# Attention and feed-forward merged into one block, with the feed-forward weights and first chunk prepared in the last attention steps

## The chip, the cores and the metric

The kernel runs on one core of one Trainium2 chip. The metric is the device time of one execution in microseconds; the median of three runs is given with the lowest and the highest.

## What is computed

A transformer block with modulation (adaLN), four sequences of 1024 tokens and width 256, all float32. `mod` gives six rows per sequence; `ga` and `gb` are gates kept at least 0.25 away from zero.

```python
h = _layernorm(x) * (1 + ca) + sa
cq, ckv = _gelu(h @ wq + bq), _gelu(h @ wkv + bkv)
q = _gelu(concat([cq @ wqc + bqc, rope(h @ wqr + bqr)]))        # 16 heads of 16
k = _gelu(concat([ckv @ wkc + bkc, rope(h @ wkr + bkr)]))
attn = softmax(causal(q @ k.T / 4)); out = attn @ (ckv @ wv + bv)
x = x + ga * (out @ wo + bo)
h = _layernorm(x) * (1 + cb) + sb
w, idx = top_k(sigmoid(h @ gate_weight.T), 2); w = 2.5 * w / w.sum()
y = shared(h) + sum over e of combine[:, e] * ((silu(h @ w_gate[e].T) * (h @ w_up[e].T)) @ w_down[e].T)
x = x + gb * y                                                  # 8 routed experts of 128, shared of 256
```

## The kernel before

`stage_a` does attention in 192 steps, twelve for each of sixteen groups of four heads: transposed scores, exponentials on ScalarE, and products with the values two steps later, while natural scores and their row maxima for sixteen steps ahead run on TensorE and VectorE. It stores the result to memory as `x1`, four sequences of two chunks of 512 tokens. `stage_b` is a second block with its own tensors: it loads the feed-forward weights, splits each into a high and a low float32r part (VectorE casts, GpSimd subtracts), and prepares the first chunk (normalise, transpose, router, ranks). Then each chunk passes through ten experts (two shared, eight routed): gate and up products, silu, weight, hidden tile split in two parts, and down products two experts later. A loop of three turns and a fourth written out cover the four sequences, two chunks each, and the next chunk's preparation is spread over the experts of the one before. The block boundary and the start of `stage_b` set the order around the change.

Of the kernel before, what the change touches and what calls it, by code (L numbers as in the profile page):

```python
# [23 lines left out]
P = 128  # L24
# [16 lines left out]
class Counter:  # L41

    def __init__(self, ctx, nc, name, per_turn):
        self.sem = ctx.enter_context(nc.semaphore(name))
        self.per_turn = per_turn

    def at(self, turn, k):

        return turn * self.per_turn + (max(k, 0) + 1)

    def before(self, turn, k):

        return turn * self.per_turn + (k + 1)


def start_counters(nc, counters):  # L60

    with nc.Block() as block:
        @block.sync
        def _(sp):
            for c in counters:
                sp.sem_inc(c.sem, 1)


# [13 lines left out]
TAIL = 12  # L82

# [78 lines left out]

def fill_order():

    act, dve = [], []
    for job in PREPARE:
        (act if job[0] in ("xt", "lat", "feat") else dve).append(job)
    for t in range(NSTEP + TAIL):
        for a in range(PAIRS):
            if t < NSTEP:  # L170
                act += [("st", t, 2 * a), ("st", t, 2 * a + 1)]
            if t + LEAD < NSTEP:
                dve.append(("nat", t + LEAD, a))
        if turn_max_at(t) is not None:
            dve.append(("tmax", turn_max_at(t)))
        if turn_out_at(t):
            dve.append(("turn", *turn_out_at(t)))
        for (c, f), at in OUT_T_AT.items():
            if finish_at(t, at) is not None:
                act.append(("out_t", finish_at(t, at), c, f))  # L180
# [17 lines left out]
def stage_a(nc, d, ident, gate_all, mod_all):  # L198
    with ExitStack() as ctx:
# [5 lines left out]
        w_lat = sb("w_lat", [P, 2, 2 * 64])  # L205
        w_qr, w_kr = sb("w_qr", [P, 2, DR]), sb("w_kr", [P, 2, DR])
        w_c = sb("w_c", [P, 2, P])
        w_v = sb("w_v", [P, E])
        w_o = sb("w_o", [P, 2, E])
        bias = sb("bias", [P, 5])  # L210
        cT, sT = sb("cT", [P, 2, B]), sb("sT", [P, 2, B])
        bv_row, bo_row = sb("bv_row", [P, E]), sb("bo_row", [P, E])
        cos_t, sin_t = sb("cos_t", [P, S]), sb("sin_t", [P, S])
# [3 lines left out]
        ones = sb("ones", [2, S])  # L217

        x = sb("x", [P, NT, E])
        out_nat = sb("out_nat", [P, NT, E])  # L220
        out_t = sb("out_t", [P, 2, S])
        probs = sb("probs", [P, PB, GH, BANK])
        v = sb("v", [P, B, NT, H, HD + 1])
        op_q, op_k = sb("op_q", [P, SLOTS, PAIRS, S], F32R), sb("op_k", [P, SLOTS, PAIRS, S], F32R)
        parts = sb("parts", [P, 2, 2, BANK])
        latent = sb("latent", [P, S])
        raw = sb("raw", [P, 2, BANK])
        out_raw = sb("out_raw", [P, BANK])
        inv_sum = sb("inv_sum", [P, CT, GH])
        stats, mean_var = sb("stats", [P, NT, 6]), sb("mean_var", [P, 2, NT, 2])  # L230
        rstd = sb("rstd", [P, 2, NT])
# [5 lines left out]

        x_hats = (x, out_nat)
# [34 lines left out]

        N_WLOAD = 9
# [3 lines left out]
        block = ctx.enter_context(nc.Block())  # L278

        @block.sync  # L280
        def _(sp):
# [11 lines left out]
            sp.dma_start(d["causal_sb"][:], d["causal"].rearrange("a p n -> p a n")).then_inc(causal_loaded, 16)  # L293
            sp.wait_ge(ones_set, 1)
            for base in (0, 64):
                sp.dma_start(op_k[base + ROWS:base + ROWS_M].bitcast(F32).rearrange("p a h s -> p (a h) s"),
                             ones[:].unsqueeze(1).broadcast_to([2, SLOTS * PAIRS, S])).then_inc(ones_loaded, 16)
# [53 lines left out]

            for t in range(NSTEP + TAIL):
# [12 lines left out]
                for half in range(2):  # L365
                    b = finish_at(t, PROJ_AT[2 * half + 1])
                    if b is not None:
                        store_x1(b, half)
            sp.wait_ge(x1_stored, 32 * B)

        @block.gpsimd
        def _(pool):
# [23 lines left out]
            nc.gpsimd.tensor_copy(causal[:], d["causal_sb"][:, 0, :]).then_inc(masks_set, 1)  # L396
            nc.gpsimd.tensor_copy(causal_t[:], d["causal_sb"][:, 1, :]).then_inc(masks_set, 1)
# [30 lines left out]

            pool.wait_ge(w_late, 32)
            pool.wait_ge(dve_done, DVE_NO["gate", B - 1] + 1)  # L430
            for t in range(NSTEP + TAIL):
# [3 lines left out]
                for q, at in PROJ_AT.items():  # L435
                    if finish_at(t, at) is not None:
                        add_projection(finish_at(t, at), q)

        @block.scalar
        def _(act):  # L440
# [95 lines left out]
            for t in range(NSTEP + TAIL):  # L536
# [5 lines left out]
                for (c, f), at in OUT_T_AT.items():  # L542
                    if finish_at(t, at) is not None:
                        evacuate_out(finish_at(t, at), c, f)

        @block.vector
        def _(dve):
# [169 lines left out]
            for t in range(NSTEP + TAIL):  # L717
# [3 lines left out]
                if turn_max_at(t) is not None:  # L721
                    max_to_rows(turn_max_at(t))
                if turn_out_at(t):
                    normalise(*turn_out_at(t))
                for q, at in PROJ_AT.items():
                    if finish_at(t, at) is not None:
                        gate_projection(finish_at(t, at), q)

        @block.tensor
        def _(pe):  # L730
# [119 lines left out]
            def scores_t(t, a):  # L850
# [4 lines left out]
                if s == 0 and a == 0:  # L855
                    pe.wait_ge(m_loaded[slot], N_MAX * (n // SLOTS + 1))
                    if n == 0:
                        pe.wait_ge(ones_loaded, 32)
# [86 lines left out]
            for t in range(NSTEP + TAIL):  # L945
# [9 lines left out]
                if turn_max_at(t) is not None:  # L955
                    transpose_max(turn_max_at(t))
                if turn_out_at(t):
                    turn_out(*turn_out_at(t))
                for (c, f), at in OUT_T_AT.items():
                    if finish_at(t, at) is not None:  # L960
                        transpose_out(finish_at(t, at), c, f)
# [3 lines left out]


def stage_b(nc, d, ident, gate_all, mod_all, out):
    with ExitStack() as ctx:
        sb = lambda n, s, t=F32: ctx.enter_context(nc.sbuf_tensor(n, s, t))
        sem = lambda n: ctx.enter_context(nc.semaphore(n))  # L970
        counters = []

        def cnt(name, per_turn):
            counters.append(Counter(ctx, nc, name, per_turn))
            return counters[-1]

        ps = ctx.enter_context(nc.psum_tensor("ps_ffn", [P, 8, BANK], F32))


        OUT_BANK, FRONT_BANK = 4, 6  # L980

        w_in = sb("w_in", [P, 2, 2, NF * 2 * HID], F32R)
        w_out = sb("w_out", [P, 2, NF * E], F32R)
        staged = sb("staged", [P, 4, 3, E])
        w_router = sb("w_router", [P, 2, NE])
        lower = sb("lower", [P, NE, NE])
        neg_half = sb("neg_half_b", [P, CT])
        x1 = sb("x1_b", [P, 2, CT, E])
        res = sb("res", [P, 2, CT, E])
        x_hat = sb("x_hat_b", [P, CT, E])  # L990
        h_t = sb("h_t", [P, 2, CH])
        h_parts = sb("h_parts", [P, 2, 2, 2, CH], F32R)
        stats, mean_var, rstd = sb("stats_b", [P, CT, 6]), sb("mean_var_b", [P, CT, 2]), sb("rstd_b", [P, CT])
        logits_t = sb("logits_t", [NE, CH])
        ex = sb("ex", [P, CT, NE])
        prob = sb("prob", [P, CT, NE])
        beats, ties = sb("beats", [P, CT, NE, NE]), sb("ties", [P, CT, NE, NE])
        rank = sb("rank", [P, CT, NE])
        combine = sb("combine", [P, CT, NE])
        total, inv = sb("total", [P, CT]), sb("inv", [P, CT])  # L1000
        combine_t = sb("combine_t", [NE, CH])
        share = sb("share", [P, 2, NE, CH])
        act_g = sb("act_g", [P, 3, CH])
        hidden = sb("hidden", [P, 2, CH])
        hid_parts = sb("hid_parts", [P, 3, 2, CH], F32R)
        scaled = sb("scaled", [P, 2, BANK])
        y = sb("y", [P, 2, CT, E])
        mod = sb("mod_b", [P, 2, 4, 2])
        gate = sb("gate_b", [P, 2, E])
        combine_d = nc.dram_tensor("combine_d", [2, NE, CH], F32, kind="Internal").ap()  # L1010

        raw_loaded = [sem(f"raw_loaded{i}") for i in range(4)]
        small_loaded = sem("small_loaded")
        w_hi, w_lo = sem("w_hi"), sem("w_lo")
        ticks = [sem(f"tick_b{i}") for i in range(3)]

        x1_loaded = [cnt(f"x1_loaded{i}", 16) for i in range(2)]
        res_loaded = [cnt(f"res_loaded_b{i}", 16) for i in range(2)]
        chain = cnt("chain_b", 2 * CHAIN)
        mod_ready = cnt("mod_ready_b", 2)  # L1020
        var_ready, rstd_ready, xhat_ready = cnt("var_ready_b", 2), cnt("rstd_ready_b", 2), cnt("xhat_ready_b", 2 * CT)
        xt_done, ht_ready = cnt("xt_done_b", 4), cnt("ht_ready_b", 4)
        h_hi, h_lo = cnt("h_hi", 2), cnt("h_lo", 2)
        logit_done, logit_ready = cnt("logit_done", 2), cnt("logit_ready", 2)
        logit_t_done, exp_ready = cnt("logit_t_done", 2), cnt("exp_ready", 2)
# [506 lines left out]
```

## Time and profile before

| | |
|---|---|
| time, median of 3 runs | 1308.92 us (1289.35 to 1314.68) |
| the profiled execution: time, span | 1286.2 us, 1284.2 us |
| TensorE busy | 1118.3 us, 87% of the span |
| VectorE busy | 725.2 us, 56% |
| ScalarE busy | 488.1 us, 38% |
| GpSimd busy | 348.5 us, 27% |
| gate and up products (L1407, 128x512) | 960, 242.9 us busy |
| down products (L1407, 128x256) | 960, 138.1 us busy |

The profile has the span in forty slices of 32 us; a digit is the busy share in tenths, and PEclk the granted TensorE clock in tenths. The handoff from attention to feed-forward lies at the two 4s in the row of PE.

```profile
PE   5735978999999999999999988448998998999997
PEclk9776875999999999999999996867999999999999
```

### The profile page before, as it was taken

What the parts mean: (1) busy time and instruction counts of PE and PEld (TensorE: products, weight loads), DVE (VectorE), ACT (ScalarE), POOL (GpSimd) and SP (SyncE); (2) the same over time, 40 slices, a digit from 0 to 9 for tenths busy, and PEclk for the clock granted to TensorE, in tenths of its full rate; (3) what the DMA queues carried; (4) which work ended last, traced back from release to release, by engine and by line L of the source; (5) the groups of instructions that cost most, each with busy time, mean ns of one, the idle gap of its engine ahead of it and who ended that gap; (6) DMA issues with size and microseconds to landing.
All of it is one profiled execution on the core that took longest, in us unless ns stands there. A gap on an engine that the chain in (4) does not pass through costs nothing. (4 is left out here: it accounts for less than half of the span.)

```text
span 1284.2 us, 18268 instructions
## 1 busy us (share of the span) xinstructions
PE 1118.3 (87%) x6796; PEld 648.1 (50%) x6796; DVE 725.2 (56%) x1156; ACT 488.1 (38%) x1013; POOL 348.5 (27%) x269
## 2 busy tenths in 40 slices
PE   5735978999999999999999988448998998999997
PEld 2313433444444444444444432226876877778786
DVE  5443667666666665676665640155655566555543
ACT  2123524666655555566655665100211211102110
POOL 1224531010012000110002000166554555554554
PEclk9776875999999999999999996867999999999999
DMA  6177421331134222142231000232203113032020
GB/s 227 63 166 182 178 92 74 58 65 37 28 67 100 51 52 49 37 83 51 51 67 51 2 2 1 73 117 99 96 20 115 66 49 115 0 115 82 17 100 17
DMA packets 54475, 93.63 MB, mean 73 GB/s; under 512 B 6820, under 2 KB 38180, under 8 KB 53380
## 3 DMA queue, kind: packets, MB, share of 16 engines
q1 hardware_dynamic: 51908, 90.90, 26.4%
q10 hardware_dynamic: 2496, 1.78, 0.4%
q8 instruction: 46, 0.75, 0.3%
q14 instruction: 25, 0.20, 0.1%
HBM read 66.70 MB, written 25.30 MB: 72 GB/s over the span
## 5 line engine op out<-in xcount | busy, mean ns | idle before, releaser
L641 DVE TENSOR_REDUCE top<-ps_attn 128x2 f32<-128x1024 f32 (+3 forms) x384 | 352.4, 955 | 154.3 <-PE ps_attn L840 113.2
L519 ACT ACTIVATE probs<-ps_attn 128x512 f32<-128x512 f32 (+3 forms) x768 | 337.7, 491 | 241.2 <-PE ps_attn L868 190.1
L1407 PE MATMUL ps_ffn<-h_parts,w_in 128*128 128x512 f32 x960 | 242.9, 403 | 4.5 <-DVE hidden L1299 4.4
L1407 PEld LDWEIGHTS ps_ffn<-h_parts,w_in 128*128 128x128 f32 x960 | 179.5, 193 | 44.7 <-DVE hidden L1299 5.8
L864 PE MATMUL ps_attn<-op_q,op_k 50*128 50x512 f32 (+3 forms) x768 | 170.2, 440 | 20.6 <-ACT probs L519 16.9
L836 PE MATMUL ps_attn<-op_k,op_q 48*128 48x512 f32 (+3 forms) x768 | 161.2, 436 | 13.7 <-DVE top L641 5.4
L1191 ACT ACTIVATE act_g<-ps_ffn 128x512 f32<-128x512 f32 x80 | 47.9, 599 | 320.0 <-PE ps_ffn L1407 320.0
L887 PE MATMUL ps_attn<-probs,v 128*17 128x512 f32 (+3 forms) x1536 | 166.3, 506 | 0.0
L426 POOL TENSOR_TENSOR x<-x,proj 128x512 f32<-128x512 f32 x16 | 20.4, 1274 | 468.1 <-DVE proj L688 468.1
L1407 PE MATMUL ps_ffn<-w_out,hid_parts 128*128 128x256 f32 x960 | 138.1, 297 | 7.8 <-POOL hid_parts L1139 7.8
L1299 DVE TENSOR_TENSOR hidden<-ps_ffn,act_g 128x512 f32<-128x512 f32 x80 | 55.2, 690 | 157.9 <-POOL act_g L1131 132.8
L864 PEld LDWEIGHTS ps_attn<-op_q,op_k 50*128 50x128 f32 x768 | 73.6, 188 | 138.6 <-ACT probs L519 99.4
L1407 PEld LDWEIGHTS ps_ffn<-w_out,hid_parts 128*128 128x128 f32 x960 | 130.9, 204 | 19.4 <-issue 15.0
L1131 POOL TENSOR_TENSOR act_g<-act_g,share 128x512 f32<-128x512 f32 x64 | 86.0, 1343 | 159.0 <-ACT act_g L1191 159.0
L1139 POOL TENSOR_TENSOR hid_parts<-hidden,hid_parts 128x512 fp32r<-128x512 f32 x80 | 103.5, 1294 | 32.9 <-DVE hid_parts L1304 32.9
L836 PEld LDWEIGHTS ps_attn<-op_k,op_q 48*128 48x128 f32 x768 | 72.7, 192 | 58.3 <-DVE top L641 23.5
L840 PE MATMUL ps_attn<-causal,ident_b 128*128 128x128 bf16 x512 | 74.7, 229 | 0.0
L868 PE MATMUL ps_attn<-causal_t,ident_b 128*128 128x128 bf16 x512 | 74.4, 228 | 0.0
L384 POOL TENSOR_TENSOR parts<-raw,parts 128x512 fp32r<-128x512 f32 x32 | 40.7, 1275 | 92.4 <-ACT raw L489 53.8
L840 PEld LDWEIGHTS ps_attn<-causal,ident_b 128*128 128x128 bf16 x512 | 29.3, 98 | 47.8 <-issue 38.2
L868 PEld LDWEIGHTS ps_attn<-causal_t,ident_b 128*128 128x128 bf16 x512 | 29.3, 98 | 45.4 <-issue 35.9
L1304 DVE CAST hid_parts<-hidden 128x512 fp32r<-128x512 f32 x80 | 49.8, 622 | 2.7
(132 smaller groups left out, 858.5 us busy)
## 6 DMA issues: line engine op xcount, KB each, us to landing
qk_parts<-parts SPq DMA_DIRECT2D x32, 512.0 KB, 2.8
share<-combine_d SPq DMA_DIRECT2D x8, 2048.0 KB, 7.2
op_k<-qk_parts SPq DMA_DIRECT2D x96, 128.0 KB, 4.4
op_q<-qk_parts SPq DMA_DIRECT2D x96, 128.0 KB, 4.6
x<-in_x SPq DMA_DIRECT2D x6, 1024.0 KB, 6.9
x<-x SPq DMA_DIRECT2D x8, 512.0 KB, 3.2
x_b<-x SPq DMA_DIRECT2D x8, 512.0 KB, 5.6
res<-x SPq DMA_DIRECT2D x8, 512.0 KB, 4.9
```

What stands on the lines that cost most here:

```text
L519: nc.scalar.activation(probs[:, t % PB, h, 0:w], ps[:, act_bank(job), 0:w], ACT.Exp, scale=float(HD) ** -0.5).then_inc(act_done, 1)
L641: nc.vector.tensor_reduce(top[:, n % 2, kc, :, a * NT + i], ps[:, dve_bank(job):dve_bank(job) + 2, 0:width(s)], AX.X, ALU.max).then_inc(dv ...
L836: last = nc.tensor.matmul(ps[:, bank + h, 0:w], op_q[rows, slot, a, i * P:(i + 1) * P], op_k[rows, slot, a, kc * BANK:kc * BANK + w], star ...
L840: last = nc.tensor.matmul(ps[:, bank + h, w - P:w], ident_b[:], causal[:], start=False, stop=True)
L864: last[h] = nc.tensor.matmul(ps[:, bank[h], 0:w], op_k[rows, slot, a, j * P:(j + 1) * P], op_q[rows, slot, a, q0:q0 + w], start=True, stop ...
L868: last[h] = nc.tensor.matmul(ps[:, bank[h], 0:P], ident_b[:], causal_t[:], start=False, stop=True)
L887: last = nc.tensor.matmul(ps[32 * h:32 * h + HD + 1, PV_BANK, o:o + w], v[:, n // G, j, (n % G) * GH + h, :], probs[:, t % PB, h, 0:w], st ...
L1131: nc.gpsimd.tensor_tensor(act_g[:, n % 3, :], act_g[:, n % 3, :], share[:, i, x_, :], ALU.mult).then_inc(weighed.sem, 1)
L1139: nc.gpsimd.tensor_tensor(hid_parts[:, n % 3, 1, :], hidden[:, n % 2, :], hid_parts[:, n % 3, 0, :].bitcast(F32), ALU.subtract).then_inc(h ...
L1299: nc.vector.tensor_tensor(hidden[:, n % 2, :], ps[:, 2 * (n % 2) + 1, :], act_g[:, n % 3, :], ALU.mult).then_inc(hid_ready.sem, 1)
L1304: nc.vector.tensor_copy(hid_parts[:, n % 3, 0, :], hidden[:, n % 2, :]).then_inc(hid_hi.sem, 1)
L1407: last = nc.tensor.matmul(dst, stationary(a), moving(c), start=start and k == 0, stop=stop and k == 2, skip_group_check=True)
```

## The change

Both blocks become one, `block_of_both`, with one list of steps for each engine: steps 0 to 191 are attention, and expert n of the eighty stands at step 194 + n, its down products two steps later. There are no loops any more, and the semaphores count through. Feed-forward tensors lie over attention tensors that are no longer used at that time: the weights over the tensors of the preparation, the first chunk over the operand slots of finished head groups, the expert tiles over the probabilities. The weights are loaded and split in steps 146 to 165, both parts on GpSimd, through one staging buffer in three pieces (before: four buffers, high parts on VectorE). The first chunk is loaded at step 170 and prepared in steps 174 to 187, in the PSUM slots of the attention; later chunks are prepared as before. The copy of ones into the key operands is issued once for each slot, and the causal mask is loaded into the buffer of the gate bias.

```diff
+CHUNKS = B * NC
+EXPERTS = CHUNKS * NF
+LAG = 2
+W_AT = 146
+FRONT_0 = {"load": 170, "stats": 174, "hat": 176, "turn": 181, "router": 182, "logits": 183, "rank": 183, "spread": 187}
+B_AT = NSTEP + 2
+FRONT_AT = (2, 4, 6, 8)
+T_END = B_AT + EXPERTS + LAG
+
+
+def expert_at(t):
+
+    return t - B_AT if 0 <= t - B_AT < EXPERTS else None
+
+
+def out_t_at(t):
+
+    jobs = [(finish_at(t, at), c, f) for (c, f), at in OUT_T_AT.items()]
+    jobs = [(b, c, f) for b, c, f in jobs if b is not None and (b, c) != (B - 1, 1)]
+    return jobs + ([(B - 1, 1, 0), (B - 1, 1, 1)] if t == B_AT + LAG else [])
+
+
+def front_chunk(n):
+
+    c = n // NF + 1
+    return (c, n % NF) if c < CHUNKS else (None, None)
+
+
...
+        w_in = over("w_in", at_prepare, [P, 2, 2, NF * 2 * HID], F32R)
+        w_out = over("w_out", at_prepare + 2 * 2 * NF * 2 * HID * 4, [P, 2, NF * E], F32R)
+        assert at_prepare + (2 * 2 * NF * 2 * HID + 2 * NF * E) * 4 <= prepare_end
+        x1 = over("x1_b", slot[0], [P, 2, CT, E])
+        x_hat = over("x_hat_b", slot[0] + 2 * CT * E * 4, [P, CT, E])
+        h_t = over("h_t", slot[0] + 3 * CT * E * 4, [P, 2, CH])
+        share = [over(f"share{i}", slot[1 + 2 * i], [P, NE, CH]) for i in range(2)]
+        h_parts = over("h_parts", slot[2], [P, 2, 2, 2, CH], F32R)
+        act_g = over("act_g", at_probs, [P, 3, CH])
+        hidden = over("hidden", at_probs + 3 * CH * 4, [P, 2, CH])
+        hid_parts = over("hid_parts", at_probs + 5 * CH * 4, [P, 3, 2, CH], F32R)
+        res = over("res", at_nat, [P, 2, CT, E])
+        y = over("y", at_out_t, [P, 2, CT, E])
+        scaled = over("scaled", at_x, [P, 2, BANK])
+
+        staged = sb("staged", [P, 3, E])
+        logits_t = over("logits_t", slot[0] + 2 * CT * E * 4, [NE, CH])
+        combine_t = over("combine_t", slot[0] + 2 * CT * E * 4 + CH * 4, [NE, CH])
...
+            def load_expert(e):
+                o = 2 * HID * e
+                for k in range(3):
+                    if e > 0:
+                        sp.wait_ge(w_lo, 3 * (e - 1) + k + 1)
+                    src = d["w_in_t"][k, :, o:o + 2 * HID] if k < 2 else d["w_out_t"][:, e * E:(e + 1) * E]
+                    sp.dma_start(staged[:, k, :], src).then_inc(raw_loaded[k], 16)
+
...
+            def load_chunk(c):
+
+                if c < 2:
+                    sp.wait_ge(act_full, ACT_NO["st", 13 * NS - 1, GH - 1] + 1)
+                    sp.wait_ge(x1_stored, 32)
+                else:
+                    sp.wait_ge(b_xhat, CT * (c - 1))
+                if c >= 2 and c % NC == 0:
+                    sp.wait_ge(x1_stored, 32 * (c // NC + 1))
+                sp.dma_start(x1[:, c % 2], chunk_of(d["x1"], c)).then_inc(x1_loaded[c % 2], 16)
+
...
+            def combine_weights(c):
+                sp.wait_ge(ct_ready, c + 1)
+                sp.dma_start(combine_d[c % 2], combine_t[:]).then_inc(combine_stored, 16)
+                sp.wait_ge(combine_stored, 16 * (c + 1))
+                if c == 0:
+                    sp.wait_ge(act_full, ACT_NO["st", 14 * NS - 1, GH - 1] + 1)
+                if c == 1:
+                    sp.wait_ge(act_full, ACT_NO["st", NSTEP - 1, GH - 1] + 1)
+                if c >= 2:
+                    sp.wait_ge(weighed, NE * (c - 1))
+                sp.dma_start(share[c % 2][:], combine_d[c % 2:c % 2 + 1].broadcast_to([P, NE, CH])).then_inc(
+                    share_loaded[c % 2], 16)
+
...
+            for t in range(T_END):
                 n, s = t // NS, t % NS
+                if t >= W_AT and (t - W_AT) % 2 == 0 and (t - W_AT) // 2 < NF:
+                    load_expert((t - W_AT) // 2)
+                if t == FRONT_0["load"]:
+                    sp.dma_start(w_router[:], d["gate_w_t"].rearrange("(k p) e -> p k e", p=P)).then_inc(small_loaded, 16)
+                    sp.dma_start(lower[:], d["lower"].unsqueeze(0).broadcast_to([P, NE, NE])).then_inc(small_loaded, 16)
+                    load_chunk(0)
+                    load_chunk(1)
+                if t == FRONT_0["spread"]:
+                    combine_weights(0)
...
+            def split_expert(e):
+
+                if e == 0:
+                    pool.wait_ge(pv_done, (B - 1) * G * NS)
+                (in_hi, out_hi), (in_lo, out_lo) = parts_of(e, 0), parts_of(e, 1)
+                for k, (hi, lo) in enumerate(((in_hi[:, 0], in_lo[:, 0]), (in_hi[:, 1], in_lo[:, 1]), (out_hi, out_lo))):
+                    pool.wait_ge(raw_loaded[k], 16 * (e + 1))
+                    nc.gpsimd.tensor_copy(hi, staged[:, k, :]).then_inc(w_hi, 1)
+                    pool.wait_ge(w_hi, 3 * e + k + 1)
+                    nc.gpsimd.tensor_tensor(lo, staged[:, k, :], hi.bitcast(F32), ALU.subtract).then_inc(w_lo, 1)
+
...
+            for t in range(T_END):
+                if t >= W_AT and (t - W_AT) % 2 == 1 and (t - W_AT) // 2 < NF:
+                    split_expert((t - W_AT) // 2)
+                if t == FRONT_0["stats"]:
+                    chunk_deviation(0)
+                if t == FRONT_0["turn"]:
+                    chunk_lo(0)
+                if expert_at(t) is not None:
+                    expert(expert_at(t))
...
+            def gate_hidden(n):
+                job = ("gu", n)
+                act.wait_ge(dve_full, DVE_NO[job] + 1)
+                if n == 0:
+                    act.wait_ge(pv_done, NSTEP)
+                if n >= 3:
+                    act.wait_ge(dve_done, DVE_NO["gu", n - 3] + 1)
+                nc.scalar.activation(act_g[:, n % 3, :], ps[:, dve_bank(job), :], ACT.Silu).then_inc(gated, 1)
...
+            def chunk_transpose(c):
+
+                if c == 0:
+                    dve_slot_free(("fturn",))
+                    bank = dve_bank(("fturn",))
+                else:
+                    pe.wait_ge(ct_ready, c)
+                    bank = FRONT_BANK
+                if c == 1:
+                    pe.wait_ge(act_done, len(ACT_NO))
+                    pe.wait_ge(raw_out_ready, NG * NC)
+                for f in range(2):
+                    for t in range(CT):
+                        pe.wait_ge(b_xhat, CT * c + t + 1)
+                        last = nc.tensor.transpose(ps[:, bank + f, t * P:(t + 1) * P], x_hat[:, t, f * P:(f + 1) * P],
+                                                   ident[:])
+                    last.then_inc(xt_done, 1)
+                if c == 0:
+                    pe.sem_inc(dve_full, 1)
+
...
+            def gate_up(n):
+                job = ("gu", n)
+                c, e = n // NF, n % NF
+                if c == 0:
+                    pe.wait_ge(w_lo, 3 * (e + 1))
+                if e == 0:
+                    pe.wait_ge(h_hi, c + 1)
+                    pe.wait_ge(h_lo, c + 1)
+                dve_slot_free(job)
+                for u in range(2):
+                    for f in range(2):
+                        o = (2 * e + u) * HID
+                        last = products(ps[:, dve_bank(job) + u, :], lambda a: w_in[:, f, a, o:o + HID],
+                                        lambda k: h_parts[:, c % 2, k, f, :], f == 0, f == 1)
+                last.then_inc(dve_full, 1)
+
+            def down(n):
+                c, e = n // NF, n % NF
+                if e == 0 and c == 0:
+                    pe.wait_ge(act_done, len(ACT_NO))
+                if e == 0 and c > 0:
+                    pe.wait_ge(scaled_ready, 2 * c)
+                pe.wait_ge(hid_hi, n + 1)
+                pe.wait_ge(hid_lo, n + 1)
+                for t in range(CT):
+                    last = products(ps[:, OUT_BANK + t // 2, (t % 2) * E:(t % 2 + 1) * E],
+                                    lambda a: hid_parts[:, n % 3, a, t * P:(t + 1) * P],
+                                    lambda k: w_out[:, k, e * E:(e + 1) * E], e == 0 and t % 2 == 0, e == NF - 1)
+                last.then_inc(down_done, 1)
+
+            def expert(n):
+                gate_up(n)
+                c, e = front_chunk(n)
+                if c is not None:
+                    if e == FRONT_AT[0] + 1:
+                        chunk_transpose(c)
+                    if e == FRONT_AT[1]:
+                        chunk_router(c)
+                    if e == FRONT_AT[2]:
+                        chunk_logits(c)
+                    if e == FRONT_AT[3]:
+                        chunk_combine(c)
+
+            for t in range(T_END):
                 if t < NSTEP:
                     scores_t(t, 0)
                 if t + LEAD < NSTEP:
@@ -954,537 +1457,31 @@
                     weigh_values(t - V_LAG)
                 if turn_max_at(t) is not None:
                     transpose_max(turn_max_at(t))
+                for name, step in (("turn", chunk_transpose), ("router", chunk_router), ("logits", chunk_logits),
+                                   ("spread", chunk_combine)):
+                    if t == FRONT_0[name]:
+                        step(0)
+                if expert_at(t) is not None:
+                    expert(expert_at(t))
                 if turn_out_at(t):
                     turn_out(*turn_out_at(t))
...
-            for e in range(NF):
-                pool.wait_ge(w_hi, e + 1)
-                for lo, hi, raw in ((parts_of(e, 1)[0], parts_of(e, 0)[0], staged[:, e % 4, 0:2, :]),
-                                    (parts_of(e, 1)[1], parts_of(e, 0)[1], staged[:, e % 4, 2, :])):
-                    last = nc.gpsimd.tensor_tensor(lo, raw, hi.bitcast(F32), ALU.subtract)
-                last.then_inc(w_lo, 1)
-                if e == 0:
-                    front_1(0, 0)
-                if e == 2:
-                    front_2(0, 0)
...
-            def split_weights(e):
-                dve.wait_ge(raw_loaded[e % 4], 32 * (e // 4 + 1))
-                w_in_hi, w_out_hi = parts_of(e, 0)
-                nc.vector.tensor_copy(w_in_hi, staged[:, e % 4, 0:2, :])
-                nc.vector.tensor_copy(w_out_hi, staged[:, e % 4, 2, :]).then_inc(w_hi, 1)
-
-            front_1(0, 0)
-            split_weights(0)
-            front_2(0, 0)
-            split_weights(1)
-            front_3(0, 0)
-            split_weights(2)
-            front_4(0, 0)
-            split_weights(3)
-            front_5(0, 0)
-            front_6(0, 0)
-            for e in range(4, NF):
...
-            front_transpose(0, 0)
-            front_router(0, 0)
-            front_logits(0, 0)
-            front_combine(0, 0)
-
-            def turn_body(turn, last):
-                for i in range(2):
-                    nxt = (turn, 1) if i == 0 else (turn + 1, 0)
-                    for e in range(NF):
-                        gate_up(turn, i, e)
-                        if not (i and last):
-                            if e == FRONT_AT[0] + 1:
-                                front_transpose(*nxt)
-                            if e == FRONT_AT[1]:
-                                front_router(*nxt)
-                            if e == FRONT_AT[2]:
-                                front_logits(*nxt)
-                            if e == FRONT_AT[3]:
-                                front_combine(*nxt)
-                        if e >= LAG:
-                            down(turn, i, e - LAG)
-                        elif i == 1:
-                            down(turn, 0, NF - LAG + e)
-                for e in range(NF - LAG, NF):
-                    down(turn, 1, e)
-
-            with pe.Fori(0, B - 1) as t:
-                turn_body(t, False)
...
+                if expert_at(t - LAG) is not None:
+                    down(expert_at(t - LAG))
```

## Rows read from the trace of the kernel before

**Rows 1.** Two stretches of ten us: engines' busy us, granted TensorE clock, DMA share, GB/s.
```profile
core 0: us, PE busy (x) PEld busy (x) DVE busy (x) ACT busy (x) POOL busy (x), PEclk, DMA share, GB/s
...
820.00:830.00 10.00, 0.00 (x0) 0.00 (x0) 0.69 (x2) 0.00 (x0) 1.51 (x2) 0.64 0.18 56
...
850.00:860.00 10.00, 4.45 (x13) 3.42 (x14) 7.94 (x24) 0.00 (x0) 4.23 (x3) 0.50 0.15 46
```

**Rows 2.** Timeline, 811 to 857 us: start, length, engine, line, tiles, count [idle before].
```profile
811.56 0.41 PE L887 MATMUL ps_attn<-probs,v 128*17 128x128 f32 x8
...
836.89 1.26 POOL L1146 TENSOR_TENSOR w_in<-staged,w_in 128x512 fp32r<-128x512 f32 x1 [14.91 <-DVE w_out L1328]
838.11 0.72 POOL L1146 TENSOR_TENSOR w_out<-staged,w_out 128x256 fp32r<-128x256 f32 x1
...
856.22 7.71 PE L1407 MATMUL ps_ffn<-h_parts,w_in 128*128 128x512 f32 x24
```

**Rows 3.** Groups by line from 900 to 1280 us: count | busy, mean ns | idle before.
```profile
L1407 PE MATMUL ps_ffn<-h_parts,w_in 128*128 128x512 f32 x876 | 216.9, 397 | 0.1
...
L1407 PE MATMUL ps_ffn<-w_out,hid_parts 128*128 128x256 f32 x912 | 130.2, 296 | 7.8 <-POOL hid_parts L1139 7.8
```

More of the change, by code:

```diff
@@ L82 @@
 TAIL = 12
+CHAIN = 13
 ACT_BANKS, ACT_SLOTS = 4, 3
@@ L236, in stage_a @@
         proj = sb("proj", [P, 2, 2, E])
+        at_prepare = nc.sbuf_base
+        w_lat = sb("w_lat", [P, 2, 2 * 64])
+        w_qr, w_kr = sb("w_qr", [P, 2, DR]), sb("w_kr", [P, 2, DR])
+        w_c = sb("w_c", [P, 2, P])
+        w_v = sb("w_v", [P, E])
+        bias = sb("bias", [P, 5])
+        bv_row = sb("bv_row", [P, E])
+        cos_t, sin_t = sb("cos_t", [P, S]), sb("sin_t", [P, S])
+        ones = sb("ones", [2, S])
+        parts = sb("parts", [P, 2, 2, BANK])
+        latent = sb("latent", [P, S])
@@ new lines, in hidden_lo, with expert @@
+            def hidden_lo(n):
+                pool.wait_ge(hid_hi, n + 1)
+                if n >= 3:
+                    pool.wait_ge(down_done, n - 2)
+                nc.gpsimd.tensor_tensor(hid_parts[:, n % 3, 1, :], hidden[:, n % 2, :],
+                                        hid_parts[:, n % 3, 0, :].bitcast(F32), ALU.subtract).then_inc(hid_lo, 1)
+            def expert(n):
+                e = n % NF
+                if e >= 2:
+                    weigh(n)
+                if n >= 1:
+                    hidden_lo(n - 1)
+                c, _ = front_chunk(n)
+                if c is not None and e == FRONT_AT[0]:
+                    chunk_deviation(c)
+                if c is not None and e == FRONT_AT[1]:
+                    chunk_lo(c)
@@ L541, in _ @@
                         copy_out(*copy_out_at(t))
[L542 to L544 removed]
+                if t == FRONT_0["rank"]:
+                    router_exp(0)
+                if expert_at(t) is not None:
+                    gate_hidden(expert_at(t))
+                    c, e = front_chunk(expert_at(t))
+                    if c is not None and e == FRONT_AT[2]:
+                        router_exp(c)
+                for job in out_t_at(t):
+                    evacuate_out(*job)
         @block.vector
@@ L715, in _, with chunk_statistics @@
                     max_to_rows(*job[1:])
-            for t in range(NSTEP + TAIL):
+            def chunk_statistics(c):
+                dve.wait_ge(x1_loaded[c % 2], 16 * (c // 2 + 1))
+                for t in range(CT):
+                    last = nc.vector.bn_stats(stats_b[:, t, :], x1[:, c % 2, t, :])
+                last.then_inc(chain, 1)
+                dve.wait_ge(chain, CHAIN * c + 1)
+                if c > 0:
+                    dve.wait_ge(b_xhat, CT * c)
+                for t in range(CT):
+                    last = nc.vector.bn_aggr(mean_var_b[:, t, :], stats_b[:, t, :])
+                last.then_inc(chain, 1)
+                dve.wait_ge(chain, CHAIN * c + 2)
+                nc.vector.tensor_scalar(rstd_b[:], mean_var_b[:, :, 1], EPS, None, ALU.add).then_inc(b_var, 1)
@@ new lines, in expert @@
+            def expert(n):
+                c, e = front_chunk(n)
+                if c is not None:
+                    if e == FRONT_AT[0]:
+                        chunk_statistics(c)
+                    if e == FRONT_AT[0] + 1:
+                        chunk_normalise(c)
+                    if e == FRONT_AT[1]:
+                        chunk_modulate(c)
+                    if e == FRONT_AT[1] + 1:
+                        chunk_logits(c)
+                    if e == FRONT_AT[2] + 1:
+                        chunk_ranks(c)
+                    if e == FRONT_AT[3] + 1:
+                        chunk_spread(c)
+                hidden_tile(n)
+                if n % NF == LAG - 1 and n >= NF:
+                    residual(n // NF - 1)
@@ L718, in _ @@
+            for t in range(T_END):
                 for a in range(PAIRS):
@@ L722, in _ @@
                     max_to_rows(turn_max_at(t))
+                for name, step in (("stats", chunk_statistics), ("hat", chunk_normalise), ("turn", chunk_modulate),
+                                   ("router", chunk_logits), ("rank", chunk_ranks), ("spread", chunk_spread)):
+                    if t == FRONT_0[name]:
+                        step(0)
+                if expert_at(t) is not None:
+                    expert(expert_at(t))
                 if turn_out_at(t):
@@ new lines, in chunk_router @@
+            def chunk_router(c):
+                if c == 0:
+                    dve_slot_free(("frouter",))
+                    pe.wait_ge(small_loaded, 32)
+                bank = dve_bank(("frouter",)) if c == 0 else FRONT_BANK
+                pe.wait_ge(ht_ready, 2 * c + 2)
+                for f in range(2):
+                    last = nc.tensor.matmul(ps[0:NE, bank, :], w_router[:, f, :], h_t[:, f, :],
+                                            start=(f == 0), stop=(f == 1))
+                last.then_inc(logit_done, 1)
+                if c == 0:
+                    pe.sem_inc(dve_full, 1)
@@ new lines, in chunk_logits @@
+            def chunk_logits(c):
+                if c == 0:
+                    dve_slot_free(("flogits",))
+                bank = dve_bank(("flogits",)) if c == 0 else FRONT_BANK + 1
+                pe.wait_ge(logit_ready, c + 1)
+                for t in range(CT):
+                    last = nc.tensor.transpose(ps[:, bank, t * NE:(t + 1) * NE], logits_t[:, t * P:(t + 1) * P],
+                                               ident[0:NE, 0:NE])
+                last.then_inc(logit_t_done, 1)
+                if c == 0:
+                    pe.sem_inc(dve_full, 1)
@@ new lines, in chunk_combine, with products @@
+            def chunk_combine(c):
+                if c == 0:
+                    dve_slot_free(("fspread",))
+                bank = dve_bank(("fspread",)) if c == 0 else FRONT_BANK
+                pe.wait_ge(combine_ready, c + 1)
+                for t in range(CT):
+                    last = nc.tensor.transpose(ps[0:NE, bank, t * P:(t + 1) * P], combine[:, t, :], ident[:])
+                last.then_inc(ct_done, 1)
+                if c == 0:
+                    pe.sem_inc(dve_full, 1)
+            def products(dst, stationary, moving, start, stop):
+                for k, (a, c) in enumerate(((0, 0), (0, 1), (1, 0))):
+                    last = nc.tensor.matmul(dst, stationary(a), moving(c), start=start and k == 0, stop=stop and k == 2,
+                                            skip_group_check=True)
+                return last
@@ new lines, in expert @@
+            def expert(n):
+                gate_up(n)
+                c, e = front_chunk(n)
+                if c is not None:
+                    if e == FRONT_AT[0] + 1:
+                        chunk_transpose(c)
+                    if e == FRONT_AT[1]:
+                        chunk_router(c)
+                    if e == FRONT_AT[2]:
+                        chunk_logits(c)
+                    if e == FRONT_AT[3]:
+                        chunk_combine(c)
+            for t in range(T_END):
```

667 lines of the change are left out of this document (238 added, 429 removed).

## Prediction

> The change acts at the handoff between the two blocks and in the feed-forward part behind it. There TensorE is the limit once it has work, but at the handoff it has none: the last product of probabilities and values ends at 812 us, and the first expert product starts at 856.2 us, after the weights were loaded and split and the first chunk was normalised and routed [rows 2]. From 820 to 830 us TensorE does nothing, and from 850 to 860 us its granted clock is half [rows 1].
>
> What the handoff costs in all: by 900 us 84 of the 960 gate and up products and 48 of the 960 down products are done, since 876 and 912 lie behind it [rows 3]. At the later rate (216.9/876 and 130.2/912 us each) these are 27.7 us of work, so a smooth start would lie at 872.3 us. The change lets the experts begin as soon as the values are done: 872.3 - 812 = 60 us to win. About 5 us of that, the last output turn and projection, stays on TensorE, so 55 us go. The continuous schedule should also drop most of the 7.8 us in which down products waited for the low parts at the ends of the loop's turns [rows 3]: 6 us.
>
> What it adds: the first chunk's transposes and router in the last sixteen attention steps, where TensorE has gaps, perhaps 4 us; fewer free banks while the first experts and the last projection interleave, 3 us. The split on GpSimd is ten experts of some 4 us (two subtractions took 1.26 and 0.72 us [rows 2], copies about as much again), in twenty steps of some 3 us; it should hide. Sum: -55 - 6 + 4 + 3 = -54 us, 1255 us from the median and 1235 us from the fastest run before.
>
> The strongest way to end on the other side: SyncE waits in order for the split before it loads the next group's maxima, so all 40 us of GpSimd work and some 20 us of the first chunk's chain come to lie in the attention steps; then 1315 us.
>
> I predict 1243 us, 1222 to 1264, with chances 0.94 faster, 0.04 within 2%, 0.02 slower.

## The result: 1238.38 us, faster by 4.1%

The changed kernel takes 1238.38 us (median of 4 runs, 1237.29 to 1247.2), the kernel before in the same comparison 1302.67 us (4 runs, 1289.35 to 1314.68). The ratio is 0.9593, with a 95% interval of 0.9506 to 0.9681. The profiled execution took 1237.72 us, its span is 1235.9 us, 48.3 us less than the span before. The medians lie 64.3 us apart: the profiled execution before, 1286.2 us, was quicker than all four of its timed runs.

| | before | after |
|---|---|---|
| span of the profiled execution | 1284.2 us | 1235.9 us |
| TensorE busy | 1118.3 us, 87% | 1109.5 us, 90% |
| VectorE busy | 725.2 us, 56% | 705.8 us, 57% |
| ScalarE busy | 488.1 us, 38% | 484.7 us, 39% |
| GpSimd busy | 348.5 us, 27% | 357.0 us, 29% |

The same two lines of the page, now in slices of 31 us: the two 4s of the handoff are gone, and in these tenths the clock has no dip after the attention's end.

```profile
PE   5643778999999999999999999889999999999997
PEclk9776876599999899999999999999999999999999
```

The two stretches of [rows 1] in the trace after, with the columns as there. TensorE is busy for all ten us where it did nothing and where it had 4.45 us, and its granted clock is full in both (1.00, the 2.4 GHz level), where it was 0.64 and half (0.50, 1.2 GHz).

```profile
820.00:830.00 10.00, 10.00 (x61) 6.86 (x62) 1.62 (x3) 3.03 (x6) 2.56 (x2) 1.00 0.13 43
...
850.00:860.00 10.00, 10.00 (x55) 8.35 (x54) 3.65 (x6) 0.60 (x1) 7.26 (x5) 1.00 0.01 2
```

The timeline after, for [rows 2]: GpSimd's split of one weight piece in the attention steps, then the last product with the values and, directly behind it, the first expert products.

```profile
734.95 0.39 POOL L581 CAST w_out<-staged 128x256 fp32r<-128x256 f32 x1
...
735.42 0.73 POOL L583 TENSOR_TENSOR w_out<-staged,w_out 128x256 fp32r<-128x256 f32 x1
...
825.63 0.41 PE L1284 MATMUL ps_attn<-probs,v 128*17 128x128 f32 x8
...
825.97 5.42 PEld L1401 LDWEIGHTS ps_attn<-h_parts,w_in 128*128 128x128 f32 x24 [0.21 <-issue]
825.97 5.86 PE L1401 MATMUL ps_attn<-h_parts,w_in 128*128 128x512 f32 x24
```

The gap of 44.25 us between the two kinds of product (811.97 to 856.22) is down to nothing. The groups by line from 860 us to the end hold the same 876 and 912 products as [rows 3], and the wait of the down products for the low part has gone from 7.8 to 1.9 us:

```profile
L1401 PE MATMUL ps_attn<-h_parts,w_in 128*128 128x512 f32 x876 | 218.2, 397 | 0.0
...
L1401 PE MATMUL ps_attn<-w_out,hid_parts 128*128 128x256 f32 x912 | 127.9, 291 | 2.0 <-POOL hid_parts L607 1.9
```

Four instants cut the span into stretches: the first transpose of an output turn (early in the attention steps), the last start of a product with the values, and the start of the first and of the last write of the result tile `y` on VectorE. They come from the rows of these lines and tiles, which give the first and the last start. For the result tile, before and then after:

```profile
L1319 DVE TENSOR_TENSOR y<-res,scaled x16: 691/692/695, 924.4 to 1280.1; 128x512 f32<-128x512 f32 x16
```
```profile
L1084 DVE TENSOR_TENSOR y<-res,scaled x16: 691/692/695, 886.3 to 1231.8; 128x512 f32<-128x512 f32 x16
```

| stretch, us | before | after | difference |
|---|---|---|---|
| start to the first output turn | 232.1 | 240.9 | +8.8 |
| to the last product with the values (811.7, 825.8) | 579.6 | 584.9 | +5.3 |
| to the first result write: the handoff and the first chunk | 112.7 | 60.5 | -52.2 |
| to the last result write: seven more chunks | 355.7 | 345.5 | -10.2 |
| to the end | 4.1 | 4.1 | 0 |

How much of the two shorter stretches TensorE was busy is in the columns of [rows 1]; the first number behind the length is its busy time. First the handoff and the first chunk, before and after, then the seven chunks behind it, before and after:

```profile
811.70:924.40 112.70, 73.84 (x346) 56.24 (x339) 54.28 (x117) 13.13 (x20) 57.47 (x46) 0.77 0.30 101
825.80:886.30 60.50, 58.57 (x326) 48.25 (x319) 30.20 (x62) 12.81 (x19) 31.70 (x24) 1.00 0.20 71
924.40:1280.10 355.70, 329.55 (x1772) 270.11 (x1770) 193.88 (x365) 59.91 (x88) 183.62 (x137) 0.97 0.18 64
886.30:1231.80 345.50, 325.88 (x1772) 267.20 (x1770) 187.42 (x352) 57.31 (x86) 181.84 (x137) 0.97 0.19 66
```

At the handoff the idle time of TensorE fell from 38.9 to 1.9 us, and its busy time by 15.3 us: the first chunk's own products had moved ahead, and the granted clock of the stretch rose from 0.77 to 1.00. Over the seven chunks its idle time fell by 6.5 us and its busy time, for the same 1772 products, by 3.7 us.

### The profile page after: what moved, and what is told of

It is laid out like the page before. It is cut to its first block, busy times and chain, and to the rows that moved or that the text cites. A ratio compares the mean times of both kernels' runs of the same rounds, so it can differ in the third digit from the quotient of the medians.

```text
span 1235.9 us, 17625 instructions
## 1 busy us (share of the span) xinstructions
PE 1109.5 (90%) x6796; PEld 641.4 (52%) x6796; DVE 705.8 (57%) x1119; ACT 484.7 (39%) x1011; POOL 357.0 (29%) x309
## 4 chain that ended last, share of the span: by engine, by line
PE 67%; DVE 12%; issue 5%; ACT 4%; POOL 4%; DMA 3%; SPq 2%; ACTq 1%; DVEq 0%; POOLq 0%
PE ps_attn L1401 18%; PE ps_attn L1261 11%; PE ps_attn L1284 10%; PE ps_attn L1233 9%; DVE top L866 6%; PE ps_attn L1237 4%; PE ps_attn L1265 4%; ACT probs L721 3%; DMA qk_parts<-parts 3%; PE ps_attn L1316 2%; SPq L391 2%; POOL act_g L600 1%; DVE x_hat_b L963 1%; POOL hid_parts L607 1%; PE ps_attn L1294 1%
## 5 line engine op out<-in xcount | busy, mean ns | idle before, releaser
L1401 PE MATMUL ps_attn<-h_parts,w_in 128*128 128x512 f32 x960 | 239.0, 397 | 1.1 <-DVE hidden L1058 1.1
L1401 PEld LDWEIGHTS ps_attn<-h_parts,w_in 128*128 128x128 f32 x960 | 176.0, 189 | 39.0 <-issue 1.6
L1261 PE MATMUL ps_attn<-ops 50*128 50x512 f32 (+3 forms) x768 | 172.1, 445 | 21.2 <-ACT probs L721 16.9
L753 ACT ACTIVATE act_g<-ps_attn 128x512 f32<-128x512 f32 x80 | 47.9, 599 | 327.0 <-PE ps_attn L1401 327.0
L1233 PE MATMUL ps_attn<-ops 48*128 48x512 f32 (+3 forms) x768 | 163.0, 441 | 13.5 <-DVE top L866 5.1
L1058 DVE TENSOR_TENSOR hidden<-ps_attn,act_g 128x512 f32<-128x512 f32 x80 | 55.2, 690 | 175.3 <-POOL act_g L600 139.2
L1261 PEld LDWEIGHTS ps_attn<-ops 50*128 50x128 f32 x768 | 74.1, 190 | 140.3 <-ACT probs L721 100.4
L1401 PE MATMUL ps_attn<-w_out,hid_parts 128*128 128x256 f32 x960 | 134.7, 291 | 2.7 <-POOL hid_parts L607 1.9
L1401 PEld LDWEIGHTS ps_attn<-w_out,hid_parts 128*128 128x128 f32 x960 | 126.6, 196 | 15.0 <-issue 8.3
L1233 PEld LDWEIGHTS ps_attn<-ops 48*128 48x128 f32 x768 | 73.9, 195 | 58.8 <-DVE top L866 23.5
```

The source lines that it names most:

```text
L753: nc.scalar.activation(act_g[:, n % 3, :], ps[:, dve_bank(job), :], ACT.Silu).then_inc(gated, 1)
L1058: nc.vector.tensor_tensor(hidden[:, n % 2, :], ps[:, dve_bank(job) + 1, :], act_g[:, n % 3, :], ALU.mult).then_inc(dve_done, 1)
L1233: last = nc.tensor.matmul(ps[:, bank + h, 0:w], op_q[rows, slot, a, i * P:(i + 1) * P], op_k[rows, slot, a, kc * BANK:kc * BANK + w], star ...
L1261: last[h] = nc.tensor.matmul(ps[:, bank[h], 0:w], op_k[rows, slot, a, j * P:(j + 1) * P], op_q[rows, slot, a, q0:q0 + w], start=True, stop ...
L1401: last = nc.tensor.matmul(dst, stationary(a), moving(c), start=start and k == 0, stop=stop and k == 2, skip_group_check=True)
```

## Experiments: what held the experts at the handoff

Theory A: the split of the weights held them. Theory B: the first chunk's chain (normalise, transpose, router, ranks) held them, and the split would hide behind the first experts. Each was put back alone, then both. These three kernels were timed in 4 runs each, against a kernel before with a median of 1296.5 us (7 runs). The stretches are read from one profile of each. In all of them the first chunk's load stays at step 170.

### Weights late

```diff
-        beats = over("beats", at_staged, [P, CT, NE, NE])
+        beats = sb("beats", [P, CT, NE, NE])
...
-                if t >= W_AT and (t - W_AT) % 2 == 0 and (t - W_AT) // 2 < NF:
-                    load_expert((t - W_AT) // 2)
+                if t == NSTEP:
+                    for e in range(NF):
+                        load_expert(e)
...
-                if t >= W_AT and (t - W_AT) % 2 == 1 and (t - W_AT) // 2 < NF:
-                    split_expert((t - W_AT) // 2)
+                if t == NSTEP + 1:
+                    for e in range(NF):
+                        split_expert(e)
...
-                    dve.wait_ge(w_lo, 3 * NF)
```

The loads are SyncE's, the split is GpSimd's. `beats` gets a buffer of its own, so that the ranks need not wait for the split.

> The changed kernel with the load and the split of all ten experts' weights put back to the end of attention (steps 192 and 193, ahead of GpSimd's expert work, as in the kernel before); the first chunk stays early. Theory A, the split held the experts at the handoff: ten splits of three casts and three subtractions (0.40 and 0.73 us each in the profile after, 34 us) and some 10 us of waits for loads start near 826 us, so that the first down product moves from 838 us to about 874 us, and the time from 1238 to about 1274 us. Theory B, the first chunk's chain held them and the split would hide behind the first experts: 1248 us at most.

Measured: 1268.75 us (1257.75 to 1279.98), ratio to the kernel before 0.9797 (0.9704 to 0.989, so a gain of 2% is not settled). In the profile (span 1256.0 us) the handoff stretch is 88.5 us (817.9 to 906.4), 28.0 us more than in the changed kernel, and the seven chunks behind it are as there, 345.4 us. TensorE's waits from 815 to 870 us, with the sum, the times and the longest, name the split and then the first low part, which GpSimd reaches only when all ten experts are split:

```profile
PE ps_attn L1402 <- POOL hid_parts L608: 19.7, 1, 19.7
PE ps_attn L1402 <- POOL w_out L584: 5.2, 1, 5.2
```

So B falls: the split alone brings 28 us of the handoff back. It does so in this order of work, with all ten experts split ahead of the first low part, as in the kernel before; a split taken expert by expert between the low parts wasn't tried. A named the right wait, and sized it 8 us too large: the first down product came at 857.0 us and not at 874, since GpSimd waited only 0.8 us for loads and the attention ended earlier here (817.9 and not 825.8 us).

### First chunk late

```diff
-FRONT_0 = {"load": 170, "stats": 174, "hat": 176, "turn": 181, "router": 182, "logits": 183, "rank": 183, "spread": 187}
+FRONT_0 = {"load": 170, "stats": 192, "hat": 193, "turn": 193, "router": 193, "logits": 193, "rank": 193, "spread": 193}
```

> The changed kernel with the first chunk's statistics, transposes, router, ranks and spread put at steps 192 and 193, behind the last product with the values; the weights stay early. Theory A (the split was what held the experts): little comes back, 1248 us at most. Theory B (the chain held them): the chain from the transposes to the first expert product took 15.8 us in the trace before, and the round trip of the combine weights follows it, less the 5 us that the chunk no longer takes in the attention steps: about 1253 to 1262 us.

Measured: 1255.3 us (1246.7 to 1263.42), ratio 0.9665 (0.957 to 0.9759), and a handoff stretch of 78.8 us (825.5 to 904.3), 18.3 us more than in the changed kernel. TensorE's waits, again from 815 to 870 us, are those of the chain, and the first expert product starts at 842.2 us:

```profile
PE ps_attn L1393 <- DVE combine L1033: 4.7, 1, 4.7
PE ps_attn L1356 <- DVE x_hat_b L963: 2.5, 1, 2.5
PE ps_attn L1369 <- DVEq L979: 1.7, 1, 1.7
```

These waits and three smaller ones make TensorE idle for 11.6 us of the stretch, against 1.9 us in the changed kernel; the other 8.6 of the 18.3 us are busy time, the chunk's own products above all. So A alone falls too: each of the two holds the experts by itself.

### Both late

The two edits together, with the low part of the chunk's tokens between the third and the fourth split.

> Both put back: weights and first chunk at steps 192 and 193 of the merged block, the chunk's pieces between the first splits, as before. If the two lie beside each other at the handoff, the time is that of the late weights alone, 1274 to 1280 us, and what is left to the kernel before (1303 us median, 1286 us profiled) is the merging alone: no end of a block and no flush at the turns, some 10 us. If the two add, 1290 us or more.

Measured: 1278.23 us (1267.69 to 1283.41), ratio 0.9831 (0.9736 to 0.9926, again not clear of 2%); the handoff stretch is 100.7 us (824.0 to 924.7), 40.2 us more than in the changed kernel. The time lies in the band for "beside each other", but only because the weights alone were sized too high; by the stretches the two mostly add, 28.0 + 18.3 = 46.3 us against 40.2, an overlap of 6 us. The kernel before needs 12.0 us more still (112.7 us), although neither the split nor the chain's normalising was early here. But two loads were: SyncE issued the first chunk's load at 742.7 us and that of the first expert's weights at 776.4 us, in the attention steps. In the kernel before the second block's first load left at 827.9 us, 5.9 us behind the end of the first block's last addition on GpSimd (822.0 us), and the first split began at 836.2 us, 24 us behind the last value product (811.97 us); here the first split began at 826.3 us, 2 us behind it. How the 12.0 us divide between the block boundary, these early loads and the split on one engine instead of two isn't shown.

```profile
L582 POOL CAST w_in<-staged x20: 396/398/592, 826.3 to 863.1; 128x256 fp32r<-128x256 f32 x20
```

### The sequence ends flushed again

The stretch of seven chunks became 10.2 us shorter, and all four merged kernels so far have it between 344.4 and 346.1 us. The kernel before finished a sequence's last two down products before the next sequence's first gate and up products. Only that order was put back, on TensorE:

```diff
+                n = expert_at(t)
+                if n and n % (2 * NF) == 0:
+                    down(n - 2)
+                    down(n - 1)
                 if expert_at(t) is not None:
                     expert(expert_at(t))
...
-                if expert_at(t - LAG) is not None:
-                    down(expert_at(t - LAG))
+                n = expert_at(t - LAG)
+                if n is not None and not (n % (2 * NF) >= 2 * NF - LAG and n < EXPERTS - LAG):
+                    down(n)
```

> The changed kernel with the down products of each sequence's last two experts put ahead of the next sequence's first gate and up products, at the three sequence ends, as the loop's turns did; nothing else. From the first to the last write of the result tile the kernel before took 355.7 us in its profile and the changed one 345.5 us. Theory F, the flush is all of that difference: this stretch takes about 355 us, and TensorE waits at each of the three ends for the low part. Rival: the flush costs only its three waits of 2 us, 6 us, and the stretch takes 351 us or less; the rest then comes from the loop and the schedule of the other engines.

Measured: one run of 1253.84 us beside 1308.31 us of the kernel before. The stretch is 363.2 us (884.7 to 1247.9), 17.7 us more than in the changed kernel, so both expectations missed it on the low side. What released TensorE ahead of the down products:

```profile
L1401 PE MATMUL ps_attn<-w_out,hid_parts 128*128 128x256 f32 x960 | 140.9, 300 | 12.3 <-POOL hid_parts L607 7.8 <-DVE scaled L1079 3.5 <-ACT out_t L735 0.8
```

The four waits for the low part are back at 7.8 us, as in [rows 3]; the 3.5 us for `scaled` are new, for the residual is still behind the next chunk's second expert on VectorE here, while the loop did it at the turn's end. These waits are only half of the 17.7 us. In the columns of [rows 1], the stretch here:

```profile
884.70:1247.90 363.20, 334.13 (x1772) 274.29 (x1770) 187.32 (x352) 57.30 (x86) 183.09 (x137) 0.95 0.18 63
```

TensorE's idle time is 9.5 us more than in the changed kernel, which the waits account for (5.9 and 3.5 us). The other 8.2 us are busy time for the same 1772 products, at a granted clock of 0.95 in place of 0.97. The flush is enough to account for the 10.2 us and the rival falls, by a single run; that the loop itself costs nothing isn't shown by it.

### The kernel before with the new operand layout

This is for the 8.8 us that the start lost.

```diff
-        op_q, op_k = sb("op_q", [P, SLOTS, PAIRS, S], F32R), sb("op_k", [P, SLOTS, PAIRS, S], F32R)
+        ops = sb("ops", [P, SLOTS, 2, PAIRS, S], F32R)
+        op_q, op_k = ops[:, :, 0], ops[:, :, 1]
...
             for base in (0, 64):
-                sp.dma_start(op_k[base + ROWS:base + ROWS_M].bitcast(F32).rearrange("p a h s -> p (a h) s"),
-                             ones[:].unsqueeze(1).broadcast_to([2, SLOTS * PAIRS, S])).then_inc(ones_loaded, 16)
+                for k in range(SLOTS):
+                    sp.dma_start(op_k[base + ROWS:base + ROWS_M, k].bitcast(F32),
+                                 ones[:].unsqueeze(1).broadcast_to([2, PAIRS, S])).then_inc(ones_loaded, 16)
...
-                        pe.wait_ge(ones_loaded, 32)
+                        pe.wait_ge(ones_loaded, 32 * SLOTS)
```

> The kernel before with only its operand tensor interleaved by slot and the ones copied by eight transfers instead of two, as in the changed kernel. Theory L: this layout delays the preparation, and the first output turn starts near 241 us as in the profile after. Rival R: the delay belongs to the single execution (the granted clock stayed at half until 240 us in one and until 220 us in the other), so it starts near 232 us here or somewhere between, and the three other runs, which all have the new layout, scatter.

Measured: one run of 1304.01 us, with the first output turn at 241.8 us. In the runs with late weights, late chunk, both and flush it starts at 234.9, 243.5, 243.4 and 237.5 us. It goes with the clock. The same stretches of ten us in this kernel and in the one with late weights, which has the same layout:

```profile
220.00:230.00 10.00, 10.00 (x53) 3.57 (x46) 5.32 (x5) 3.31 (x9) 0.00 (x0) 0.50 0.00 0
230.00:240.00 10.00, 9.88 (x51) 3.79 (x49) 4.31 (x7) 5.67 (x11) 0.00 (x0) 0.50 0.00 1
240.00:250.00 10.00, 10.00 (x63) 3.73 (x61) 5.44 (x10) 4.74 (x10) 0.00 (x0) 0.82 0.02 4
```
```profile
220.00:230.00 10.00, 9.54 (x68) 4.10 (x64) 6.54 (x6) 5.19 (x12) 0.00 (x0) 0.75 0.00 0
230.00:240.00 10.00, 10.00 (x75) 4.02 (x71) 6.02 (x12) 6.96 (x15) 0.00 (x0) 1.00 0.01 2
```

With one layout the start scatters by 9 us, with the granted clock rising before 230 or after 240 us. So R holds as far as it goes: the layout alone doesn't set it. That it has no part stays open, since the old layout has one profile only.

## Why the prediction was right in its direction and size, and which of its terms were off

**The main cause.** The gain comes from the handoff between attention and feed-forward, where TensorE had no work while weights were split and the first chunk was prepared. From the last value product to the first result write (the end of the first chunk) the kernel before took 112.7 us, the changed one 60.5 us, and TensorE's idle time in it fell from 38.9 to 1.9 us. With the weights alone put back to the handoff this stretch was 88.5 us, with the first chunk alone 78.8 us, with both 100.7 us. So 40.2 of the 52.2 us are the early split and the early chain, and both were needed: either one left at the handoff stops the experts by itself. The other 12.0 us came with the merged block even so: the first split began 24 us after the last value product in the kernel before, and 2 us after it in the merged kernel with both late. The late start of the second block is the likely cause, but the merged kernel also issued the first chunk's load and the first expert's weight load in the attention steps there, so the share of the block boundary alone isn't shown.

The trace before wouldn't have told that the split mattered. The two longest waits of TensorE in this stretch, with the sum, the times and the longest, name the chain (normalised tokens, router weights), and none of its waits names the split:

```profile
PE ps_ffn L1379 <- DVE x_hat_b L1230: 23.1, 4, 20.5
PE ps_ffn L1401 <- DVE combine L1282: 6.2, 1, 6.2
```

**The handoff term held.** The prediction took 60 us from the first products' later rate, kept 5 us for the last output turn and projection and added 3 us for scarce PSUM banks: 52 us net, against 52.2 measured. In the changed kernel the turn and projection behind the last value product took TensorE 5.5 us (0.6, 1.0 and 3.9 us by their lines). The 3 us for banks had no row behind them, and all of TensorE's idle time in the stretch is 1.9 us, so that the net came out within 0.2 us is in part chance. The term worked because it compared the whole stretch with the same count of products at the steady rate, so that the half clock and the slow first experts were in it, and not only the gap of 44 us. It named the split and the chain without saying which held TensorE, and needed not to.

**The step that failed: the schedule term, 6 us for the continuous schedule.** It was taken from the 7.8 us of waits for the low parts at the ends of the loop's turns. As a wait it was right: the down products' waits for the low parts fell from 7.8 to 1.9 us. But the seven chunks behind the first became 10.2 us shorter (355.7 to 345.5 us), for TensorE's busy time for the same 1772 products fell by 3.7 us too, and the term had nothing for that. With the down products flushed at the three sequence ends, and nothing else changed, the seven chunks took 363.2 us, 17.7 us more than in the changed kernel: 9.5 us of idle time, which the named waits explain (7.8 us again for the low parts, and 3.5 us for the residual), and 8.2 us of busy time, the granted clock of the stretch being 0.95 and not 0.97. So a named wait was only part of what the drained pipeline cost. Before and after the change the clock of the stretch is 0.97 in both, so what made the 3.7 us stays open, as does how the loop itself and the flush share the 10.2 us.

**The split hid, as the prediction said.** It was sized at 40 us of GpSimd work, hidden behind the attention steps. The thirty casts and thirty subtractions took 33.9 us of GpSimd between 683 and 742 us:

```profile
L583 POOL TENSOR_TENSOR w_in<-staged,w_in 128x256 fp32r<-128x256 f32 x20 | 14.7, 733 | 1.6
L581 POOL CAST w_in<-staged 128x256 fp32r<-128x256 f32 x20 | 7.9, 397 | 10.8 <-DMA staged<-in_w_in_t 10.8
L583 POOL TENSOR_TENSOR w_out<-staged,w_out 128x256 fp32r<-128x256 f32 x10 | 7.3, 730 | 0.8
...
L581 POOL CAST w_out<-staged 128x256 fp32r<-128x256 f32 x10 | 4.0, 398 | 0.0
```

The mis-sized part is the copy, which was put at about as much again as the subtraction: 0.40 us against 0.73. The Trainium skill, "GPSIMD Engine Reference", section 4.1, has operations with one input at roughly line rate and those with two inputs as about twice as slow on GpSimd as on VectorE. The trace agrees: 0.40 us with one input against 0.73 us with two here, and with two inputs on a tile of 128x512 0.69 us on VectorE (the result writes) against 1.28 us on GpSimd (the addition of the projection to `x`). TensorE was busy for 39.0 of the 40 us from 700 to 740 us (19.60 and 19.44 of 20 us in the trace's stretches), so the split took nothing from it. Nor did it slow VectorE's row maxima: 128x1024 reductions, which read PSUM, took 1221 ns on average from 683 to 742 us and 1221 ns from 600 to 683 us, without the split:

```profile
L866 DVE TENSOR_REDUCE top<-ps_attn 128x2 f32<-128x1024 f32 x17 | 20.0, 1221 | 4.3 <-PE ps_attn L1233 2.7 <-PE ps_attn L1237 1.6
```
```profile
L866 DVE TENSOR_REDUCE top<-ps_attn 128x2 f32<-128x1024 f32 x31 | 36.5, 1221 | 6.2 <-PE ps_attn L1233 4.7 <-PE ps_attn L1237 1.5
```

The Trainium skill, "SBUF — State Buffer", section "Who interferes with whom", says that a reduction on VectorE never contends with GpSimd on trn2, while casts can take the shared port pair and make the other engine wait. The trace agrees on both: the reductions kept their 1221 ns, and at the handoff before, with VectorE's casts running, one GpSimd subtraction took 2.67 us in place of the usual 1.27.

```profile
857.89 2.67 POOL L1146 TENSOR_TENSOR w_in<-staged,w_in 128x512 fp32r<-128x512 f32 x1 [5.34 <-DVE w_out L1328]
```

**The first chunk's cost in the attention steps** was put at 4 us. It covers transposes and router beside the last attention steps. From the first output turn to the last value product the three profiles with the chunk early took 584.9, 583.0 and 586.7 us, the two merged ones with it late 582.0 and 580.6: 3.6 us between the means. But the kernel before took 579.6 us, and 584.4 with a new operand layout and no such work, so a term of this size lies within the scatter, and no run here settles it.

**What the sum had no term for** is the start: 8.8 us were lost before the first output turn (232.1 to 240.9 us). That made the span fall by 48.3 and not by 57 us in the profiled pair, where the sum had 54. Over seven profiles, one of each kernel, the turn starts between 232.1 and 243.5 us, and where it is late, TensorE's clock stays at half until about 240 us. The old program with only the new operand layout started it at 241.8 us, and a new program at 234.9 us, so the single execution can make up most of it; that the layout has no part isn't shown, as the old layout has one profile only, and that was a quick execution. The kernel before also scatters more (1289.35 to 1314.68 us) than the changed one (1237.29 to 1247.2), so the base of the sum was uncertain by more than its small terms. The forecast of 1243 us was a choice between the sum from the median before, 1255 us, and from its fastest run, 1235 us. The medians fell by 64.3 us, 10 us more than the sum, so that 1243 came within 5 us of 1238.38 us is in part luck.

**The way to the other side didn't come.** It was that SyncE, waiting in order for the split, would bring the row maxima late and push the preparation into the attention steps, for 1315 us. TensorE would then have idled at the next groups; its 98% from 700 to 740 us shows that it didn't.

## What to carry to other kernels

Size a handoff by the whole stretch: count the work that is done at a fixed time behind it, price it at the later rate, and compare with the end of the work ahead; slow first tiles and a low clock are then included. Where several preparations stand at a handoff, ask of each whether it stops the next stage alone: here one of them left behind cost 28 or 18 us of a gain of 52, and the trace before named only one of them. Move them to engines that the earlier stage leaves idle, and let the next stage run on without draining where its loop turns; price such a drain above its named waits, which were 9.4 of 17.7 us here.

## What the runs showed that was not expected

Late in the preparation TensorE was busy for 10.00 and 9.88 of ten us from 220 to 240 us and still had the half clock (0.50, 1.2 GHz), in the profile after and in that of the old program with the new layout; it reached 1.00 only after 240 us. In the profile before and in the one with late weights it rose between 220 and 230 us. That difference of a single execution, 9 us at the first output turn, is larger than most terms of the sum.
